# First operand of the pair products taken from DRAM in one transfer, its copy inside the chip dropped, and the product with the fifth operand moved from first to last

## The edit

```diff
-PRODUCTS = [(0, 4), (0, 1), (0, 2), (1, 2), (0, 3), (1, 3), (2, 3)]
+PRODUCTS = [(0, 1), (0, 2), (1, 2), (0, 3), (1, 3), (2, 3), (0, 4)]
...
-DIRECT = {0: RS, 4: RS - 1}
+DIRECT = {4: RS - 1}
```

## What the kernel has to compute

```python
e = jnp.stack([tbl_0[ids[:, 0]], ..., tbl_38[ids[:, 38]]], axis=1)        # 512 x 39 x 32
def _cin_layer(h0, h, W):
    F0, Fi = (h0.shape[1], h.shape[1])
    K = W.shape[1]
    Wr = W.reshape(F0, Fi, K)
    return jnp.einsum('bid,bjd,ijk->bkd', h0, h, Wr)
conv1 = _cin_layer(x, x, W1)              # x is e; all field pairs
hidden1 = conv1[:, :half, :]
final1 = conv1[:, half:, :]
conv2 = _cin_layer(x, hidden1, W2)
z = jnp.sum(jnp.concatenate([final1, conv2], axis=1), axis=2)
h = jnp.concatenate([z, dense_ctx], axis=1)
h = jnp.maximum(h @ W_top1 + b_top1, 0.0)
h = jnp.maximum(h @ W_top2 + b_top2, 0.0)
y = h @ W_top3
```

## Where the time went without the edit

| | |
|---|---|
| time, median of 3 runs | 277.23 us (274.25 to 278.14) |
| the profiled execution: time, span | 276.55 us, 274.7 us |
| mean granted TensorE clock | 0.969 |
| TensorE matmul busy | 230.4 us (84%) |
| VectorE busy | 168.3 us (61%) |
| ScalarE busy | 155.8 us (57%) |
| GpSimd busy | 165.7 us (60%) |
| transfer queue of SP (q1) | 28564 packets, 41.07 MB, 46.6% of 16 engines |
| chain that ended last | PE 32%, POOL 26%, DMA 12%, SPq 10%, issue 10%, ACT 8%, DVE 2% |

### Profiler output for the unedited kernel

How to read it: one execution, slowest core, us unless ns; L and a number is a source line. 1 busy time by engine, 2 the same in 40 slices (tenths; PEclk the granted TensorE clock), 3 DMA queues, 4 the chain that set the end, 5 groups by cost and what they waited for, 6 DMA issues and landing times.

```text
span 274.7 us, 4342 instructions
## 1 busy us (share of the span) xinstructions
PE 230.4 (84%) x1476; PEld 147.1 (54%) x1476; DVE 168.3 (61%) x334; ACT 155.8 (57%) x343; POOL 165.7 (60%) x164
## 2 busy tenths in 40 slices
PE   0002979867989999999997999999998999997696
PEld 0000425334654766764552738577554875876686
DVE  2692757717757567558566388496678777764201
ACT  0010033682488936777767647497889956878101
POOL 2777777777777777777777777777777600000000
PEclk9999999995899999999999999999999999999689
DMA  7935676467765765756656678686878775300000
GB/s 223 376 94 166 205 220 177 141 171 220 242 197 150 232 185 176 215 156 213 209 162 198 177 223 254 186 238 205 247 210 227 210 239 185 99 6 2 0 0 3
DMA packets 35918, 48.34 MB, mean 176 GB/s; under 512 B 6434, under 2 KB 27756, under 8 KB 35768
## 3 DMA queue, kind: packets, MB, share of 16 engines
q1 hardware_dynamic: 28564, 41.07, 46.6%
q0 software_dynamic: 5120, 2.63, 7.3%
q10 hardware_dynamic: 2212, 4.36, 4.6%
HBM read 29.98 MB, written 5.28 MB: 128 GB/s over the span
## 4 chain that ended last, share of the span: by engine, by line
PE 32%; POOL 26%; DMA 12%; SPq 10%; issue 10%; ACT 8%; DVE 2%; ACTq 0%; POOLq 0%; DVEq 0%
POOL xg L323 26%; PE ps_h L334 12%; DMA ops<-spill 9%; SPq L298 8%; PE ps_g L366 6%; PE ps_f L372 5%; PE ps_f L379 3%; ACT gram_g L486 2%; ACT gram_g L487 2%; DMA xg<-table_in,idx 2%; ACT xdiag L481 1%; DVE z L582 1%; SPq L304 1%; DMA base_sb<-base_in 1%; ACT gram_x L489 1%
## 5 line engine op out<-in xcount | busy, mean ns | idle before, releaser
L323 POOL DMA_INDIRECT xg<-table_in,idx x160 | 165.5, 1035 | 52.9 <-issue 47.9
L582 DVE TENSOR_TENSOR z<-ops 117x384 f32<-117x384 f32 (+1 forms) x308 | 146.4, 539 | 76.6 <-DMA ops<-spill 53.2
L334 PE MATMUL ps_h<-z,w_pair 117*64 117x384 f32 (+1 forms) x616 | 128.9, 512 | 35.4 <-DVE z L582 34.6
L334 PEld LDWEIGHTS ps_h<-z,w_pair 117*64 117x64 f32 x616 | 51.9, 142 | 101.6 <-issue 50.8
L468 ACT COPY h_sb<-ps_h 128x384 f32<-128x384 f32 (+1 forms) x22 | 10.3, 469 | 65.5 <-PE ps_h L334 65.5
L366 PE MATMUL ps_g<-xdiag,hx 128*103 128x156 f32 x256 | 39.7, 305 | 5.0 <-ACT hx L473 5.0
L366 PEld LDWEIGHTS ps_g<-xdiag,hx 128*103 128x103 f32 x256 | 33.9, 169 | 17.7 <-issue 9.1
L486 ACT COPY gram_g<-ps_g 64x240 f32<-64x240 f32 (+1 forms) x43 | 25.0, 582 | 14.0 <-PE ps_g L366 13.5
L481 ACT COPY xdiag<-ps_x 32x234 f32<-32x234 f32 x84 | 29.2, 347 | 0.7
L487 ACT COPY gram_g<-ps_g 64x228 f32<-64x228 f32 (+1 forms) x43 | 24.0, 558 | 0.5
L372 PE MATMUL ps_f<-gram_g,w_c 128*128 128x144 f32 (+2 forms) x160 | 22.3, 302 | 1.1 <-ACT gram_g L487 1.1
(11 more groups left out here) (66 smaller groups left out, 90.5 us busy)
## 6 DMA issues: line engine op xcount, KB each, us to landing
ops<-spill SPq DMA_DIRECT2D x63, 351.0 KB
ops<-xg SPq DMA_DIRECT2D x80, 117.0 KB
spill<-xg SPq DMA_DIRECT2D x40, 117.0 KB
xg<-table_in,idx POOLq DMA_INDIRECT x160, 3.4
ops<-xg SPq DMA_DIRECT2D x20, 96.0 KB
w_c<-w_c_in ACTq DMA_DIRECT2D x1, 1280.0 KB, 7.8
w_t<-w_t_in ACTq DMA_DIRECT2D x2, 512.0 KB, 9.1
w_f<-w_f_in ACTq DMA_DIRECT2D x1, 640.0 KB, 9.2
```

Of the source, the lines that this page charges most:

```text
L323: gp.indirect_dma_start(out=xg[:, q % XG_SLOTS, n * D:(n + 1) * D], out_offset=None, in_=table, in_offset=bass.IndirectOffsetOnAxis(ap=idx ...
L334: mm = pe.matmul(ps_h[s * J:(s + 1) * J, c % 2, 0:half], w_pair[:, t, :], z[:, (TILES * c + t) % Z_SLOTS, s * half:(s + 1) * half], start= ...
L582: dv.tensor_tensor(z[:, k % Z_SLOTS, cols], ops[:, c % 2, a, cols], ops[:, c % 2, b, cols], ALU.mult).then_inc(z_made, 1)
```

## Timing with the edit

Slower: a run takes 2.2% more time than it did.

| | before | after |
|---|---|---|
| time, median | 276.76 us (4 runs, 274.25 to 278.14) | 282.64 us (4 runs, 280.94 to 284.30) |
| ratio to before | | 1.022, 95% interval 1.013 to 1.032 |
| profiled execution: time, span | 276.55 us, 274.7 us | 284.30 us, 282.5 us |
| mean granted TensorE clock | 0.969 | 0.970 |
| q1: packets, bytes, share of 16 engines | 28564, 41.07 MB, 46.6% | 23078, 41.07 MB, 45.6% |

What follows compares the result with a forecast made beforehand. Gathers bound it until about 160 us (a chunk every 11 us), then SP's issues, TensorE from about 217 us. Gather part nearly neutral, back-to-back gain 2 to 3 us, 2 us put down: 275.2 us, range 271.0 to 280.5.

Steps and rivals of the forecast that it cites:

- The step that failed: Where SP issues back to back: 1.7 us a chunk could be won over some five chunks; about a third kept, 2 to 3 us.
- The rival named as strongest: Five back-to-back chunks: the bare spill wait adds 1 to 2 us each, TensorE starves, 283 us; slower by over 2%: chance 0.08.
- The gather-bound part: Until about 160 us, chunks wait for their gathers: change nearly neutral, last product ending at 16.7 us against 17.0 before.
- The order of products: Within a chunk, after operand 1 lands at 9.2 us: all seven products follow in one piece, 7.5 us.
- TensorE holding the end: From about 217 us TensorE runs without a gap and profits only if earlier chunks reach it sooner.
- Why the spill takes 6 us to land: In the back-to-back stretch: the spill write queues behind the previous chunk's reads and needed 6.3 us to land.

## Looking back

### Why the prediction was wrong

The prediction was 275.2 us with a range of 271.0 to 280.5; 282.64 us was measured, so it is wrong in sign and outside its range.

**The main cause.** The kernel got slower because the queue that issues the transfers stands at its wait for the spill to land, and this wait was formerly covered by three direct copies of operand 0, while the read that replaces them is issued only behind it. In the stretch where it runs back to back, its time per chunk rose from 9.2 to 10.6 us, five chunks running, and TensorE was 7.8 us late when it took over the end. The wait grew from 1.9 to 31.1 us in all. With each chunk reading the spill of the chunk before, so that all transfers stay and only the wait goes, the changed kernel took 275.99 us against 275.75 for the kernel before (ratio 1.001, 0.997 to 1.005). The same edit on the kernel before gave 275.88 us, so it is not worth anything by itself.

**The step that failed** is about the stretch where SP issues back to back, after about 160 us. The prediction said there that two issues fewer, 1.7 us a chunk, would leave "perhaps a third of the gain: 2 to 3 us", though the wait for the spill takes their place. The landing time in it was right. The prediction took 6.3 us; measured from the end of the write's issue to the reads, it was 7.0, 4.9, 6.5, 5.9 and 5.8 us for chunks 14 to 18, mean 6.0. What was never written down is the sum around it. One round of the queue is

write (1.0) + the longer of (direct copies, landing) + reads (0.83 each).

The direct copies run beside the landing. Before, from write to reads passed 6.0, 5.2, 6.2, 5.1 and 5.5 us, mean 5.6, of which the six direct issues filled at least 5.0. Cutting them to 2.4 frees nothing, since the landing holds the place open. The new read stands behind the wait, in series: 3.31 us for four against 2.49 for three, so 0.8 us more in every round. Another 0.4 us came from the interval before the reads (6.0 against 5.6), and 0.1 from the writes and gaps. Together it is 1.4 us a chunk, and the gain, a third of it included, was never there. With the rows of the kernel before, the sum gives a loss of 0.8 us a chunk wherever the landing outlasts the six copies, as it did by up to 1.2 us in the three chunks in which SP waited.

Nor would a shorter round have paid. From 160.72 us on, the chain of the kernel before that ended last goes through TensorE and ScalarE, without one issue of the queue. With the wait taken out of the changed kernel, SP read chunk 18 at 205.23 in place of 207.74, and the time stayed at that of before.

**The rival named as strongest gave the time that came, and part of the reason.** It said that the bare wait would add 1 to 2 us in each of five back-to-back chunks, for 283 us; 1.4 us a chunk and 282.6 us were measured. But of the 1.4 us the wait added only the 0.4 by which it outlasted the copies, and 0.8 came from the read issued behind it, so that its number came so close is in part luck. A time slower by over 2% got a chance of 0.08, although the prediction's own 6.3 us against a cover of 2.4 spoke for it.

**The gather-bound part was read rightly.** That is the part up to about 160 us, where each chunk waits for its gathers, and the change was called nearly neutral there. For a chunk whose write began at 116.05 us, the spill had landed by 3.6 us (forecast 3.7), (0,1) started 9.8 us after the write and the last product ended at 17.4 us (133.40); forecast were 9.2 and 16.7, and before it was 10.9 and 17.0. Operand 0's move is neutral where the next chunk's gather is awaited anyway.

**The order of products was taken as free, and nearly is.** Changed alone, it cost 1.3 us of 275.6 (ratio 1.005, 1.001 to 1.008). With operand 0 read from the spill and the old order kept, the time was 282.09 us, so the loss sits in the source of operand 0.

**TensorE holding the end** was right as a mechanism and drawn on for the wrong side. From chunk 18 on TensorE was 7.8 us late and stayed exactly so. A stage that runs without a gap gives nothing back. One reading in that step was slightly off: two of the 14 product halves up to 238.2 us were the last chunk's small ones (117x128), so chunk 20's own were done at about 237.6.

**Why the spill takes 6 us to land** was put down to its place behind the previous chunk's reads in the same queue. Issued by ScalarE's queue instead, chunk 18's write still took 6.5 us, and the kernel 279.35 us (ratio 1.013). So the queue's own order is not needed for the slow landing. In a chunk of the changed kernel whose write found the previous reads long issued (106.40 us; the last reads were out at 101.06), it landed within 2.9 us of the end of its issue. Where the last reads had been out for 1.2 and 2.0 us, it took 4.2 and 4.0 us (writes at 157.68 and 125.43). Traffic still on the transfer engines fits all of these, but no run varied that alone, and it stays open. By the Trainium skill, "DMA: Bandwidth & Descriptors", section "Anatomy of one DMA — SWDGE (gpsimd) path", a semaphore is updated only once the last byte is confirmed landed, which makes up most of a fixed cost of about 2 us. That section describes transfers started by GpSimd, and these were started by SP. The landing within 2.9 us is in line with it; what makes it 6 us in the late chunks stays open.

### What to carry to other kernels

Before counting saved issues in an in-order queue, write its round as a sum with a maximum in it. What is issued between a transfer and the wait for its landing is free up to the landing time, and what is issued behind the wait is paid in full, so two transfers fewer can make the round longer. To learn whether a wait costs time, let it point at data that landed long ago and keep all the traffic: here that one edit told the wait (2%) from the traffic (nothing). And a write moved ahead of a wait brings its own waits with it. When the next chunk's write was put ahead of this chunk's reads, the reads had to wait for the next gather, and the time stayed at 282.25 us.

### What the runs showed of the hardware

- Fewer and larger packets, here with another source as well, saved no transfer time. The queue q1 went from 28564 to 23078 packets for the same 41.07 MB, as operand 0 now comes from DRAM in place of `xg`, in one transfer for three. Its busy share times the span stayed: 128.0 us (46.6% of 274.7) and 128.8 us (45.6% of 282.5).
- A write of 234 KB (two transfers of 117 KB) landed in under 3 us where no read had been issued for over 2.5 us, and in 4.9 to 7.0 us with the previous chunk's 1.4 MB of reads just issued, on SP's queue and on ScalarE's (6.5 us) alike.
- 7.66 MB more read from DRAM (37.64 against 29.98) cost nothing that the times show: with the wait away the kernel was at the time of before.
